# Fewer places in the experts' first pass, more in the second, and the last group of the closing sum on TensorE

**Profiler page.** The page is one execution under the profiler, slowest core; times in us unless marked ns, Lnnn a source line. Parts: engine busy times, 40 slices in busy tenths (PEclk is TensorE's granted clock), DMA queues, the critical chain, the costliest instruction groups (busy, mean ns, idle before and its releaser), DMA issues.

```text
span 439.8 us, 4522 instructions
## 1 busy us (share of the span) xinstructions
PE 317.2 (72%) x1246; PEld 182.8 (42%) x1246; DVE 321.4 (73%) x633; ACT 213.2 (48%) x333; POOL 324.2 (74%) x220
## 2 busy tenths in 40 slices
PE   0199752497769877698776976896359999999800
PEld 0155421133323333243332333452349988889800
DVE  7478748999999999999999997997682421112325
ACT  1024378335646755467555662716236555455501
POOL 5759702899999998799988998845777754556612
PEclk9999886599999999899998999999659999999965
DMA  3511919993899218993199936201122232544253
GB/s 93 109 26 81 424 46 248 295 399 140 278 318 346 88 40 207 278 407 131 42 283 308 382 121 225 84 0 39 48 80 71 79 90 84 162 130 148 65 167 119
DMA packets 44175, 73.48 MB, mean 167 GB/s; under 512 B 9481, under 2 KB 13899, under 8 KB 43510
## 3 DMA queue, kind: packets, MB, share of 16 engines
q1 hardware_dynamic: 40534, 67.57, 47.9%
q0 software_dynamic: 3040, 4.57, 3.6%
q10 hardware_dynamic: 576, 1.05, 0.6%
HBM read 62.20 MB, written 12.67 MB: 170 GB/s over the span
## 4 chain that ended last, share of the span: by engine, by line
PE 40%; DVE 30%; issue 12%; ACT 10%; DMA 4%; POOL 1%; SPq 1%; ACTq 0%; DVEq 0%; POOLq 0%; PEldq 0%
PE ps L1207 38%; DVE h_ring L1124 10%; DVE ps L1111 6%; ACT a_ring L731 3%; DMA a_ring<-y_tok 2%; DVE tok L890 1%; DVE h_ring L1194 1%; DVE ps L943 1%; PE ps L1434 1%; DVE du L1097 1%; DVE ps L1095 1%; ACT dt L666 1%; ACT work L679 1%; ACT ps L589 1%; POOL big L502 1%
## 5 line engine op out<-in xcount | busy, mean ns | idle before, releaser
L542 POOL TENSOR_TENSOR g_ring<-h_ring,big 128x1024 f32<-128x1024 f32 x64 | 149.1, 2350 | 12.0 <-DVE h_ring L1124 8.5
L1207 PE MATMUL ps<-g_ring,ident 128*128 128x512 f32 x256 | 124.0, 617 | 0.0
L1124 DVE TENSOR_TENSOR_SCAN h_ring<-a_ring,ps 128x1024 f32<-128x1024 f32 x40 | 90.8, 2281 | 0.8
L534 POOL TENSOR_TENSOR a_ring<-du,big 128x1024 f32<-128x1024 f32 x24 | 56.4, 2351 | 23.8 <-DVE du L1097 19.3
L1207 PEld LDWEIGHTS ps<-g_ring,ident 128*128 128x128 f32 x256 | 50.6, 198 | 52.6 <-issue 45.9
L1207 PE MATMUL ps<-split,sel 96*128 96x512 bf16 x112 | 36.4, 385 | 48.0 <-DVE h_ring L1124 43.0
L1124 DVE TENSOR_TENSOR_SCAN h_ring<-ps,a_ring 128x1024 f32<-128x1024 f32 x24 | 54.5, 2269 | 1.3 <-ACT ps L728 1.3
L728 ACT ACTIVATE ps<-dt,negA 128x1024 f32<-128x1024 f32 x24 | 26.9, 1121 | 52.1 <-DVE h_ring L1124 52.1
L1111 DVE TENSOR_TENSOR ps<-du,ps 128x1024 f32<-128x1024 f32 x40 | 48.0, 1214 | 2.1 <-PE ps L1207 1.9
L1207 PE MATMUL ps<-big 128*128 128x256 f32 (+2 forms) x184 | 46.8, 399 | 0.0
L1207 PEld LDWEIGHTS ps<-big,g_ring 128*128 128x128 f32 x376 | 44.9, 192 | 2.5
(11 more groups left out here) (198 smaller groups left out, 415.3 us busy)
## 6 DMA issues: line engine op xcount, KB each, us to landing
big<-bc_dram SPq DMA_DIRECT2D x88, 512.0 KB, 11.5
big<-in_W SPq DMA_DIRECT2D x30, 256.0 KB, 3.3
x_rows<-big SPq DMA_DIRECT2D x1, 3705.0 KB, 12.7
y_tok<-big SPq DMA_DIRECT2D x1, 2048.0 KB, 16.9
big<-x_rows SPq DMA_DIRECT2D x8, 195.0 KB, 2.5
big<-x_rows SPq DMA_DIRECT2D x8, 130.0 KB, 2.4
a_ring<-y_tok SPq DMA_DIRECT2D x4, 256.0 KB, 5.3
a_ring<-y_tok ACTq DMA_DIRECT2D x4, 256.0 KB, 6.1
```

The lines of the kernel that those rows point to most:

```text
L534: v.tensor_tensor(a_ring[:, u % GU, :], du[:, u // NS % 2, :], row_slot(u, 0), ALU.mult)\
L542: v.tensor_tensor(g_ring[:, u % GU, :], h_ring[:, u % GU, :], row_slot(u, 1), ALU.mult)\
L1124: v.tensor_tensor_scan(h_ring[:, n % GU, :], decay, added, 0.0, ALU.mult, ALU.add)\
L1207: return v.matmul(out_ap, lhsT, rhs, start=start, stop=stop)
```

**Starting point.**

| | us |
|---|---|
| time, median of 3 runs (lowest, highest) | 444.04 (442.44, 444.41) |
| the profiled execution: time, span | 441.54, 439.8 |
| TensorE busy, share of the span | 317.2, 72% |
| GpSimd busy, share of the span | 324.2, 74% |
| TensorE busy in 340 to 400 us | 60.0 of 60 |
| TensorE's granted clock in 325 to 330, 330 to 335, 335 to 340 us | 0.50, 0.86, 1.00 |
| last expert output of TensorE ends | 418.1 |
| loads of the choices start | 421.87 |

**Reference program.**

```
probs = softmax(xf @ Wr + br);  topk_p, topk_i = top_k(probs, 2)
pos   = cumsum(one_hot) - one_hot          # a choice's place in its expert
keep  = pos < cap                          # cap = 640 places an expert
expert_in[flat_e * cap + pos] = xf[tok]    # 8 x 640 places
h     = gelu(expert_in @ W1 + b1)          # 128 -> 512
eo    = h @ W2 + b2                        # 512 -> 128
y[tok] += eo[place] * w_norm               # two choices a token
out   = x + y
```

**Modification.** FIRST becomes 128 places: the first pass has 8 units of one tile (before: two), the second pass 8 units of four tiles (before: three), and the table 3 units of one tile (before: 7). Each engine's loop now runs through the first pass to its end before it takes up the first unit of the second. The last group of the closing sum is accumulated in PSUM by three matmuls with the identity and copied by ScalarE, where GpSimd did two additions; its store is issued second and no longer last. The buffers that are filled with zeros at the start shrink with the number of places.

```diff
-    FIRST = 2 * P
+    FIRST = P
     SPAN = CAP + FIRST
     SPARE = NE * SPAN
     ROWS = SPARE + P
     LATE = 2 * T // NSEQ
-    N_OVER = max(a + 2 * b for b in range(NE + 1) for a in range(NE + 1 - b)
-                 if a * (CAP - FIRST + 1) + b * (CAP - FIRST + P + 1) <= LATE)
+    N_OVER = LATE // (CAP - FIRST + 1)
     UNITS = ([(e, 0, FIRST // P) for e in range(NE)] + [(e, FIRST, (CAP - FIRST) // P) for e in range(NE)]
              + [(None, t, 1) for t in range(N_OVER)])
...
+    PASSES = (range(NE), range(NE, len(UNITS)))
...
+        LAST = TPG * (NG - 1)
+        STORED = (0, NG - 1, *range(1, NG - 1))
+        sum_bank = bank(0)
...
-        ZW = ROWS * (D + 2) // P // 3
+        ZW = TOPK * T * D // P // 2
...
-            for n, rows in ((3, x_rows), (2, y_tok)):
+            for n, rows in ((7, x_rows), (2, y_tok)):
...
-            for g in range(NG):
+            for g in STORED:
                 if g < NG - 1:
                     sp.wait_ge(out_ready, TPG * (g + 1))
                 else:
-                    sp.wait_ge(out_last, 1)
+                    sp.wait_ge(summed_out, 1)
...
-            js = slice(TPG * (NG - 1), NT)
-            pool.wait_ge(weighted, 1)
-            own.link(v.tensor_tensor(out_sb[:, js, :], tok[:, js, :], picked[0][:, js, :], ALU.add))
-            pool.wait_ge(weighted, 2)
-            v.tensor_tensor(out_sb[:, js, :], out_sb[:, js, :], picked[1][:, js, :], ALU.add).then_inc(out_last, 1)
...
+            act.wait_ge(sum_psum, 1)
+            v.activation(out_sb[:, LAST:NT, :], sum_bank.rearrange("p (j d) -> p j d", d=D), ACT.Copy)\
+                .then_inc(summed_out, 1)
...
-            rows_in_(0)
-            rows_in_(1)
-            hidden(0)
-            for q in range(len(UNITS)):
-                if q + 2 < len(UNITS):
-                    rows_in_(q + 2)
-                if q + 1 < len(UNITS):
-                    hidden(q + 1)
-                outputs(q)
+            for units in PASSES:
+                for q in units[:2]:
+                    rows_in_(q)
+                hidden(units[0])
+                for q in units:
+                    if q + 2 in units:
+                        rows_in_(q + 2)
+                    if q + 1 in units:
+                        hidden(q + 1)
+                    outputs(q)
+
+            mm(sum_bank, ident[:, :], tok[:, LAST:NT, :].rearrange("p j d -> p (j d)"), True, False)
+            for k in range(TOPK):
+                pe.wait_ge(weighted, k + 1)
+                last = mm(sum_bank, ident[:, :], picked[k][:, LAST:NT, :].rearrange("p j d -> p (j d)"),
+                          False, k == TOPK - 1)
+            last.then_inc(sum_psum, 1)
```

More of the change, by code:

```diff
@@ L83, in tower_kernel @@
     N_LOADS = 14
-    assert ROWS % P == 0 and CAP % P == 0 and FIRST == 2 * P and NSPLIT * NS == 32 and N_OVER <= NE
+    assert ROWS % P == 0 and CAP % P == 0 and FIRST == P and NSPLIT * NS == 32 and N_OVER <= NE
     x_rows = nc.dram_tensor("x_rows", [ROWS, D + 2], F32, kind="Internal").ap()
@@ L221, in tower_kernel @@
          z2T_ready, z2T_copied, logits_ready, shifted, exped, counted, pos_ready, idx_made, base_ready, table_ready,
-         xeT_ready, xeT_copied, hid_psum, hid_ready, out_psum, out_copied, second_ready, dest_sum, dest_ready, weighted, out_ready, out_last, out_stored,
+         xeT_ready, xeT_copied, hid_psum, hid_ready, out_psum, out_copied, second_ready, dest_sum, dest_ready, weighted, out_ready, sum_psum, summed_out, out_stored,
          chain_dve, chain_pool, chain_act) = [sem(name) for name in """
@@ L231, in tower_kernel @@
             z2T_ready z2T_copied logits_ready shifted exped counted pos_ready idx_made base_ready table_ready
-            xeT_ready xeT_copied hid_psum hid_ready out_psum out_copied second_ready dest_sum dest_ready weighted out_ready out_last out_stored
+            xeT_ready xeT_copied hid_psum hid_ready out_psum out_copied second_ready dest_sum dest_ready weighted out_ready sum_psum summed_out out_stored
             chain_dve chain_pool chain_act""".split()]
@@ L778, in gelus @@
                         .then_inc(hid_ready, 1)
-            copy_rows(0)
-            copy_rows(1)
-            gelus(0)
-            for q in range(len(UNITS)):
-                if q + 2 < len(UNITS):
-                    copy_rows(q + 2)
-                if q + 1 < len(UNITS):
-                    gelus(q + 1)
+            for units in PASSES:
+                for q in units[:2]:
+                    copy_rows(q)
+                gelus(units[0])
+                for q in units:
+                    if q + 2 in units:
+                        copy_rows(q + 2)
+                    if q + 1 in units:
+                        gelus(q + 1)
             load_choice(act, 1)
@@ L791, in _ @@
             for k in range(TOPK):
-                for j in range(TPG * (NG - 1), NT):
+                for j in range(LAST, NT):
                     last = v.activation(picked[k][:, j, :], picked[k][:, j, :], ACT.Copy, scale=wk[:, k, j:j + 1])
                 last.then_inc(weighted, 1)
+            act.wait_ge(sum_psum, 1)
+            v.activation(out_sb[:, LAST:NT, :], sum_bank.rearrange("p (j d) -> p j d", d=D), ACT.Copy)\
+                .then_inc(summed_out, 1)
         @block.vector
@@ L1179, in _ @@
             TABLE_AT = 3
[L1180 to L1187, removed]
+            for units in PASSES:
+                for q in units[:2]:
+                    destinations(q)
+                for q in units:
+                    output(q)
+                    if q == TABLE_AT:
+                        over_table()
+                    if q + 2 in units:
+                        destinations(q + 2)
             dve.wait_ge(tok_kept, NG // 2)
```

**Outcome.** The kernel now needs 1.0% less time.

The changed kernel takes 438.75 us (median of 4 runs, 436.74 to 439.73) beside 443.71 us of the kernel before (4 runs, 442.44 to 444.41): a ratio of 0.9898, 95% interval 0.9866 to 0.9931, so 3 to 6 us less. Run once more beside the kernel before (23 runs, median 442.85 us) it took 438.6 us (12 runs): 0.9911, interval 0.988 to 0.9942.

A forecast was written before the change was run, and what follows sets the result against it. The prediction took TensorE to bound the kernel from 325 us to the experts' end at 418 us. It summed 3.5 us (experts) and 1.7 us (closing) to about 5.2 of 444 us: 439.0 us, range 435.5 to 442.5 us.

The forecast's parts named there:

- The tiles: TensorE in the experts: 1.86 to 1.9 us a tile, 43 tiles instead of 47; TensorE ends about 6 us earlier.
- The border of the passes: Experts: first pass ends at about 345 us; second waits for late tokens' scatters, leaving GpSimd at 341.1 us, and their load.
- What GpSimd takes back: End of experts: seven scatters, 1.27 us apart, the last landing 6.5 us after TensorE's end, not 3.65; 3.5 us left.
- The closing sum: Closing: VectorE's four instructions take 2.89 us instead of 1.14 beside GpSimd's adds; TensorE's sum removes this overlap, 1.7 us.
- The way to slower: First pass: one-tile units wait, TensorE stays at half clock, pass takes 30 us, time 449 us; slower given 0.07.
- The fills: Start of the kernel: smaller zero fills may give some tenths of a us.

**Why the prediction was right, and what it had not seen.**

**Main cause.** About 3 us of the 5 come from the experts, because TensorE has 43 tiles to do and not 47 and is not stopped in the middle of them; about 2 us come from the closing sum. With the old closing put back the kernel took 440.75 us, with the new closing alone 440.82 us, against 443.6 us before. The experts alone, from the last positions matmul to the first load of the choices, took 93.6 to 93.8 us with 43 tiles and split loops (four profiles), 96.3 to 96.8 us with 47 tiles, whichever the loops (three profiles), and 98.4 us with 43 tiles in one loop (one).

**The tiles.** The forecast counted 1.86 to 1.9 us of TensorE a tile. Held: a four-tile unit took 7.45 us, a one-tile unit 1.9 us, both at full clock. From the last positions matmul TensorE ended its experts after 92.8 us before (325.30 to 418.09) and 86.2 us after (327.38 to 413.61), 6.6 us less, where about 6 us was forecast. One wait that it gains by was not in the forecast: before, TensorE stood still for 1.28 us at 408 us, until the rows of a unit of the table had landed; after, none of the table's three units makes it wait, and the 1.17 us at the border of the passes stand in the place of that wait.

**The border of the passes.** Forecast: the first pass ends about when the late rows land, some 20 us after the experts begin. Held: TensorE ended the first pass 19.1 us after the experts began and had the rows after 20.3 us, an idle time of 1.17 us. But the forecast gave the split of the loops no part in the sum, and this it had not seen: with the same 43 tiles in one loop the kernel took 444.16 us, no better than before. There TensorE's program has the second pass's transposes ahead of the last first-pass products; it stood 3.98 us at them, its granted clock fell to 0.50, and it ran at that until 353 us, which cost 2.5 us more. The split without the smaller first pass (47 tiles) is worth nothing, 440.82 us, the same as without it. In the experts neither part pays without the other: a smaller first pass makes TensorE reach the border before the rows, and the split lets it finish what it has.

**What GpSimd takes back.** Forecast: seven scatters of rows to HBM at the end, the last one landing 6.5 us after TensorE's end, against 3.65 us before, so that 3.5 us of the experts' gain are left. The term was mis-sized: the choices' load, which waits for that landing, started 7.36 us after TensorE's end, against 3.78 us before, so GpSimd took back 3.6 us and not 2.85 us. Eleven scatters ran back to back there: the four-tile unit before the last still had one of its four to issue when the last four-tile unit's rows were ready at 409.76 us, and the first of the last unit's own started at 411.12 us. The subtraction was also wrong: 6 less 2.85 is 3.15 us, not 3.5 us. Measured, 6.6 less 3.6 leaves 3.0 us.

**The closing sum.** Forecast: 1.7 us, as a group of VectorE's instructions no longer runs beside GpSimd's additions. VectorE's four instructions went from 2.89 to 1.14 us, 1.75 us; put back, GpSimd's additions stretched them to 3.16 us. So the mechanism is shown by its removal and its return. The page SBUF — State Buffer of the Trainium skill, section "Who interferes with whom", states that a VectorE instruction with two SBUF inputs contends with a GpSimd instruction that reads SBUF, and that issue order decides which of the two blocks. These instructions have two such inputs, and the two traces with GpSimd's additions agree: the first addition started ahead of VectorE's group both times (429.10 against 429.50 us, 429.89 against 430.02 us), and it was VectorE's group that took longer. The closing stretch averaged 16.2 us in the six profiles with the new sum (15.7 to 16.7) and 18.3 us in the two with the old (17.9 and 18.7), 2.1 us; the 0.4 us beyond VectorE's share is within the spread of these stretches, and whether the earlier store has a part in it was not tried by itself.

**The way to slower** in the forecast, TensorE at half clock through the first pass and 449 us, did not come: the granted clock was 0.50 from 327 to 333 us and 1.00 from 334 us to the end of the experts. A smaller relative of it is what the single loop ran into.

**The fills**, some tenths in the forecast, gave nothing that shows: 438.48 us with the larger, 438.60 us with the smaller.

The sum, 5.2 us, was met by 5.0 us (0.9898, 3 to 6 us by the interval). Its two terms, 3.5 and 1.7 us, were 3.0 us and about 2 us by the profiles: one a little large, one a little small. That the total comes so near is partly luck. With the subtraction done right the forecast's own terms give 3.15 + 1.7, about 4.9 us; TensorE then gained 0.6 us more than forecast, GpSimd took back 0.7 us more, and the closing gave some tenths more, so the errors offset each other.

**What to carry to other kernels.**

Where an in-order engine works off two passes and the second needs data that arrive late, look at which instruction of the second pass stands ahead of the last work of the first: a smaller first pass turns it into a wait, and moving it behind that work is part of the same change, not a detail. When the work of one engine is cut, count what the next one still has in hand at the end: here GpSimd's 1.28 us a scatter took back 3.6 of 6.6 us. And a VectorE instruction on the closing chain can pay for an addition of GpSimd that runs beside it, so such an addition is better put where VectorE does not feel it, as on TensorE here.

**What the runs showed of the hardware that was not expected.**

A wait of TensorE can cost more than itself. With the 43 tiles in one loop, 3.98 us without work were followed by half clock from about 347 to 353 us; 1.17 us at the same place left it at full clock.

The clock also fell without a difference in the program. In 210 to 215 us, in the scan, the changed kernel was granted 0.66 in one profile and 1.00 in another, and in both TensorE had been idle for 2.74 us ahead of the same products (until 210.47 and 211.13 us). The stretch in the one (from:to, length, busy us of PE, PEld, DVE, ACT, POOL, then TensorE's granted clock, DMA share, GB/s):

```profile
210.00:215.00 5.00, 4.53 (x8) 2.05 (x9) 4.97 (x4) 1.12 (x1) 5.00 (x3) 0.66 0.00 0
```

and in the other:

```profile
210.00:215.00 5.00, 3.88 (x10) 1.82 (x11) 4.96 (x4) 1.12 (x1) 5.00 (x3) 1.00 0.00 0
```

The kernel before and the changed kernel differ in the same way earlier in the scan, whose instructions were not changed: at 155 us TensorE had 2.74 us idle ahead of the same products in the profiles of both, yet the granted clock differs. The stretches before:

```profile
156.00:158.00 2.00, 2.00 (x6) 0.94 (x5) 2.00 (x2) 0.62 (x1) 2.00 (x2) 1.00 0.00 0
158.00:160.00 2.00, 2.00 (x6) 0.81 (x6) 1.97 (x2) 1.20 (x3) 2.00 (x2) 1.00 0.00 0
```

After:

```profile
156.00:158.00 2.00, 2.00 (x3) 0.68 (x2) 1.97 (x3) 1.12 (x1) 2.00 (x2) 0.50 0.00 0
158.00:160.00 2.00, 2.00 (x5) 0.91 (x4) 1.81 (x1) 0.00 (x0) 2.00 (x2) 0.76 0.00 0
```

The four records of a projection's two products took 2.74 us there instead of 1.88 us, and VectorE's next scan, 1.0 us ahead until then (157.52 against 158.50 us), started 0.6 us behind (161.97 against 161.35 us). A second dip, near 212 us, cost 1.4 us more. That is why the experts begin 2.1 us later in the profile of after, and why its span is only 2.5 us shorter. A second profile of the same kernel had only the first of the two dips. Each of four profiles with the smaller zero fills had at least one of them and none of four with the larger had either, so a part of the fills in the dips is not excluded; in the time, twelve runs of each showed no difference.
